# Logits made group by group in three turns over the strips instead of two, with the sums of gathered rows spread further

### What is the reference?

```python
mask = (sequence_ids != 0)[..., None]
gathered = item_embeddings[jnp.clip(sequence_ids - 1, 0)]
seq_emb = jnp.where(mask, gathered, 0.0)
denom = jnp.maximum(mask.sum(axis=1), 1).astype(seq_emb.dtype)
pooled = seq_emb.sum(axis=1) / denom
user_rep = pooled @ W_rec.T + b_rec
retrieved = item_embeddings[retrieved_indices].mean(axis=1)
concat = jnp.concatenate([user_rep, retrieved], axis=1)
gate = jax.nn.sigmoid(concat @ gate_W.T + gate_b)
fused = gate * user_rep + (1.0 - gate) * retrieved
logits = fused @ proj_W.T + proj_b          # (2048, 12500)
```

### What does the change do?

1. The logits go over the strips three times. Turns 0 to 24 are as before (groups 0 and 1, eight blocks). Turns 25 to 49 make the four blocks of group 2, turns 50 to 74 the four of group 3. Strips and biases are loaded, and strips split, 75 times instead of 50. In turns of four blocks `high_strip` of the next strip stands at j = 0 and `low_strip` at j = 1.
2. The dense layers move: group 1's pieces one or two iterations later in pass 3, group 2's from blocks 58 to 77 to blocks 100 to 123, group 3's from 102 to 174 to 160 to 267. Mixes, sums and low parts move with them.
3. The adds are spread: 26, 52, 126 by the end of passes 1, 2, 3 instead of 34, 68, 140, then two per three blocks instead of one per block.
4. The lanes of blocks 0 and 1 are closed in pass 0 (iterations 36 and 38) instead of at the start of pass 1; in `place_batches` the two lane slots come ahead of the slot that waits for the end of the table's split. POOL's stores, lane gathers and loads get new places in its queue.

```diff
-PIECES_PASS = {0: (7, ..., 18), 1: (27, 28, 29, 30, 31, 32, 33, 34, 35, 36, 37, 38)}
-PIECES_LOGITS = {2: (58, 60, 62, 64, 66, 67, 68, 69, 71, 73, 75, 77),
-                 3: (102, 104, 106, 108, 163, 164, 165, 166, 168, 170, 172, 174)}
-MIX_PASS, SUM_PASS, LOW_PASS = {0: 20, 1: 40}, {0: 23, 1: 43}, {0: 24, 1: 44}
-MIX_LOGITS, SUM_LOGITS, LOW_LOGITS = {2: 79, 3: 176}, {2: 84, 3: 179}, {2: 86, 3: 181}
-ADDS_PASS = (0, 34, 68, 140)
+PIECES_PASS = {0: (7, ..., 18), 1: (28, 29, 30, 31, 33, 34, 35, 36, 37, 38, 39, 40)}
+PIECES_LOGITS = {2: (100, 102, 104, 106, 112, 113, 114, 115, 117, 119, 121, 123),
+                 3: (160, 162, 164, 166, 256, 257, 258, 259, 261, 263, 265, 267)}
+MIX_PASS, SUM_PASS, LOW_PASS = {0: 20, 1: 42}, {0: 23, 1: 45}, {0: 24, 1: 46}
+MIX_LOGITS, SUM_LOGITS, LOW_LOGITS = {2: 125, 3: 270}, {2: 130, 3: 275}, {2: 132, 3: 277}
+ADDS_PASS = (0, 26, 52, 126)
...
         free = deque((group, None) for group in range(LANES * lane, GROUPS))
+        free += [(group, ("lane", 1)) for group in range(lane, LANES * lane)]
         free.append((GROUPS, ("low",)))
-        free += [(group, ("lane", 1)) for group in range(lane, LANES * lane)]
...
-    HALF_BLOCKS = NB // 2
-    LAST = 2 * NS * HALF_BLOCKS
+    GROUP_BLOCKS = G // P
+    TURNS = 3 * NS
+    STEPS = [(t, j) for t in range(TURNS) for j in range(2 * GROUP_BLOCKS if t < NS else GROUP_BLOCKS)]
+    LAST = len(STEPS)
+    def ended(t):
+        return sum(1 for turn, j in STEPS if turn <= t)
+    def group_of_step(t, j):
+        return j // GROUP_BLOCKS if t < NS else t // NS + 1
...
-            return min(len(pl.adds), ADDS_PASS[NG - 1] + max(0, n - 3))
+            return min(len(pl.adds), ADDS_PASS[NG - 1] + max(0, n - 3) * 2 // 3)
...
                 if t >= 2:
-                    sp.wait_ge(logits_moved, HALF_BLOCKS * (t - 1))
+                    sp.wait_ge(logits_moved, ended(t - 2))
...
-                if t == 11:
+                if t == 17:
                     load_pool(3)
...
-                if index == 4:
+                if index == 3:
                     store_lane(0)
                     store_lane(1)
-                    if index == 6 + 2 * turn:
+                    if index == 3 + 2 * turn:
                         gather_lane(2, turn)
-                    if index == 46 + 2 * turn:
+                    if index == 34 + 3 * turn // 2:
                         gather_lane(3, turn)
-                if index == 44:
+                if index == 33:
                     store_lane(2)
-                if index == 80:
+                if index == 59:
                     store_lane(3)
-                if index == 82:
+                if index == 61:
                     load_ret(0)
-                if index == 126:
+                if index == 110:
                     load_ret(1)
-                if index == 214:
+                if index == 212:
                     load_ret(2)
...
-                    if g == 1 and i < LANES:
-                        finish_lane(i)
+                    if g == 0 and i in (36, 38):
+                        finish_lane((i - 36) // 2)
...
-                if j == 3 and t + 1 < 2 * NS:
+                if j == (3 if t < NS else 1) and t + 1 < TURNS:
                     low_strip(t + 1)
...
-                if j == 2 and t + 1 < 2 * NS:
+                if j == (2 if t < NS else 0) and t + 1 < TURNS:
                     high_strip(t + 1)
```

More of the change, by code:

```diff
@@ L405, in _ @@
             store_pool(NG - 1)
-            for t in range(2 * NS):
-                if t + 2 < 2 * NS:
+            for t in range(TURNS):
+                if t + 2 < TURNS:
                     load_strip(t + 2)
-                if t == 11:
+                if t == 17:
                     load_pool(3)
-                if t + 1 < 2 * NS:
+                if t + 1 < TURNS:
                     load_bias(t + 1)
@@ L641, in scale_out @@
             def scale_out(t):
-                half, c = divmod(t, NS)
+                c = t % NS
+                first, last = (0, 2) if t < NS else (t // NS + 1, t // NS + 2)
                 dve.drain()
-                dve.tensor_scalar(out_scale[:, t % 2], fused_unscale[:, 2 * half:2 * half + 2],
+                dve.tensor_scalar(out_scale[:, t % 2, 0:last - first], fused_unscale[:, first:last],
                                   strip_unscale[:, c:c + 1], None, ALU.mult)
@@ L733, in _ @@
             dve.drain()
-            for n in range(LAST):
-                t, j = divmod(n, HALF_BLOCKS)
+            for n, (t, j) in enumerate(STEPS):
                 r, v = divmod(n, ROWS)
@@ L743, in _ @@
                 dve.scalar_tensor_tensor(rows[:, r % ROW_SLOTS, v], logit_ps[n % BANKS][:, 0:W],
[L744 removed]
+                                         out_scale[:, t % 2, j // GROUP_BLOCKS:j // GROUP_BLOCKS + 1], bias[:, t % 2],
                                          ALU.mult, ALU.add).then_inc(logits_moved, 1)
@@ L755, in _ @@
                 dense_step(n, MIX_LOGITS, SUM_LOGITS, LOW_LOGITS)
-                if n == NS * HALF_BLOCKS - 1:
+                if t + 1 in (NS, 2 * NS) and n + 1 == ended(t):
                     dve.drain()
-                    scale_out(NS)
+                    scale_out(t + 1)
                     dve.drain()
@@ L852, in store_rows @@
             def store_rows(r):
-                t, q = divmod(r, HALF_BLOCKS // ROWS)
-                half, c = divmod(t, NS)
-                first = half * HALF_BLOCKS + q * ROWS
+                t, j = STEPS[r * ROWS]
+                c = t % NS
+                first = group_of_step(t, j) * GROUP_BLOCKS
                 act.wait_ge(logits_moved, ROWS * (r + 1))
@@ L907, in _ @@
             for s in range(ROW_SLOTS):
-                act.wait_ge(rows_stored[s], 16 * len(range(s, 4 * NS, ROW_SLOTS)))
+                act.wait_ge(rows_stored[s], 16 * len(range(s, LAST // ROWS, ROW_SLOTS)))
         @block0.tensor
@@ L1004, in sum_strip @@
             def sum_strip(c):
-                wait_sums_read(c, 1 if c == 0 else 2 if c < 12 else 3 if c < 24 else 4)
+                wait_sums_read(c, 1 if c == 0 else 2 if c < 18 else 3)
                 pe.wait_ge(strip_squared, c + 1)
@@ L1010, in make_logits @@
             def make_logits(n):
-                t, j = divmod(n, HALF_BLOCKS)
-                half = t // NS
+                t, j = STEPS[n]
+                g = group_of_step(t, j)
                 if j == 0:
                     pe.wait_ge(strip_low, t + 1)
-                if j % 4 == 0:
-                    pe.wait_ge(fused_low, 2 * half + j // 4 + 1)
+                if j % GROUP_BLOCKS == 0:
+                    pe.wait_ge(fused_low, g + 1)
                 if n == 0:
@@ L1020, in make_logits @@
                     pe.wait_ge(logits_moved, n - BANKS + 1)
+                at_user = (g % 2 * GROUP_BLOCKS + j % GROUP_BLOCKS) * P
                 for k in range(KH):
                     for at, (f, w) in enumerate(((0, 0), (0, 1), (1, 0))):
-                        last = pe.matmul(logit_ps[n % BANKS][:, 0:W], fused[half][:, f, k, j * P:(j + 1) * P],
+                        last = pe.matmul(logit_ps[n % BANKS][:, 0:W], fused[g // 2][:, f, k, at_user:at_user + P],
                                          strip_parts[:, t % 2, w, k, :],
```

10 lines of the change are left out of this document (5 added, 5 removed).

### What does the profiler show before the change?

The page is one execution under the profiler, slowest core; times in us unless marked ns, Lnnn a source line. Parts: engine busy times, 40 slices in busy tenths (PEclk is TensorE's granted clock), DMA queues, the critical chain, the costliest instruction groups (busy, mean ns, idle before and its releaser), DMA issues. The chain is left out here.

```text
span 2324.9 us, 31173 instructions
## 1 busy us (share of the span) xinstructions
PE 2145.5 (92%) x12548; PEld 1093.0 (47%) x12548; DVE 1491.9 (64%) x1701; ACT 715.5 (31%) x947; POOL 1149.0 (49%) x830
## 2 busy tenths in 40 slices
PE   5669999987999989999998878998899999999999
PEld 4545554544555544444443433443344444444444
DVE  8998998866878764452786755876725444444343
ACT  6856775443435433232311111211112110011110
POOL 5673551888648886776488875878400000000000
PEclk9569999999999999999999989999999999999999
DMA  8998995999769999897788885988824544444452
GB/s 304 333 202 275 308 324 201 268 247 239 245 209 242 254 241 377 272 329 258 234 294 287 282 287 179 318 295 285 275 93 155 172 158 165 172 162 158 162 173 110
DMA packets 205197, 554.76 MB, mean 239 GB/s; under 512 B 20992, under 2 KB 104192, under 8 KB 201728
## 3 DMA queue, kind: packets, MB, share of 16 engines
q0 software_dynamic: 77632, 218.16, 34.5%
q1 hardware_dynamic: 74624, 232.21, 28.4%
q10 hardware_dynamic: 52800, 102.41, 11.9%
HBM read 416.21 MB, written 136.48 MB: 238 GB/s over the span
## 5 line engine op out<-in xcount | busy, mean ns | idle before, releaser
L950 PE MATMUL pooled_ps<-mid,ring 128*128 128x512 f16 x3136 | 743.6, 386 | 18.6 <-DVE mid L581 7.9
L437 POOL DMA_INDIRECT gathered<-emb,ret_rows x452 | 572.5, 1267 | 218.3 <-issue 132.5
L950 PEld LDWEIGHTS pooled_ps<-mid,ring 128*128 128x128 f16 x3136 | 296.8, 99 | 340.6 <-issue 49.4
L743 DVE SCALAR_TENSOR_TENSOR ring<-pooled_ps,out_scale,counts 128x500 f32<-128x500 f32 x320 | 235.4, 737 | 339.6 <-PE pooled_ps L1023 335.2
L1023 PE MATMUL pooled_ps<-counts,keys 128*128 128x500 f16 x1920 | 427.8, 380 | 24.0 <-DVE ring L743 18.5
L459 POOL DMA_INDIRECT gathered<-emb,ret_rows x184 | 345.9, 1880 | 142.4 <-DVE keys L558 78.0
L1023 PE MATMUL pooled_ps<-counts,mid 128*128 128x500 f16 x1920 | 411.8, 374 | 0.0
L556 DVE TENSOR_TENSOR row_hots<-pair_columns,keys 128x2048 f16<-128x2048 f16 x256 | 312.8, 1222 | 78.9 <-PE count_ps L932 76.4
L932 PE MATMUL count_ps<-keys,row_hots 128*128 128x98 f16 x4096 | 283.6, 226 | 83.5 <-DVE keys L558 68.5
L598 DVE TENSOR_TENSOR gathered<-gathered 128x1024 f32<-128x1024 f32 x196 | 240.3, 1226 | 173.8 <-DMA gathered<-emb,ret_rows 159.2
L932 PEld LDWEIGHTS count_ps<-keys,row_hots 128*128 128x128 f16 x4096 | 253.4, 108 | 164.8 <-DVE keys L558 82.4
(11 more groups left out here) (96 smaller groups left out, 1018.3 us busy)
## 6 DMA issues: line engine op xcount, KB each, us to landing
logits<-ring ACTq DMA_DIRECT2D x100, 1000.0 KB, 6.0
ring<-emb_parts SPq DMA_DIRECT2D x147, 512.0 KB, 5.6
counts<-proj_t SPq DMA_DIRECT2D x50, 1000.0 KB, 5.5
counts<-emb SPq DMA_DIRECT2D x14, 1792.0 KB, 10.5
mid<-emb SPq DMA_DIRECT2D x49, 512.0 KB, 7.2
emb_parts<-ring SPq DMA_DIRECT2D x49, 512.0 KB, 5.8
counts<-proj_b SPq DMA_DIRECT2D x50, 250.0 KB, 3.6
gathered<-emb,ret_rows POOLq DMA_INDIRECT x652, 6.0
```

The lines of the kernel that those rows point to most:

```text
L437: pool.indirect_dma_start(slots[group][:, a], None, source, column(block, r * SLOT + a))\
L743: dve.scalar_tensor_tensor(rows[:, r % ROW_SLOTS, v], logit_ps[n % BANKS][:, 0:W], out_scale[:, t % 2, j // 4:j // 4 + 1], bias[:, t % 2], ...
L950: last = pe.matmul(pooled_ps[:, m], ring_v[:, p % RING, c, part, m * P:(m + 1) * P], cvt[:, p % CVT, c], start=(i == 0 and c == 0 and part ...
```

### What were the times without the change?

| | us |
|---|---|
| median of 3 runs | 2323.01 |
| lowest and highest | 2322.44, 2327.87 |
| the profiled execution | 2326.6 |
| its span, first to last instruction | 2324.9 |
| mean granted PE clock in it | 0.957 |

### What was predicted before the run?

PE was taken as the floor, with short gather supply above it. 2324.9 - 45 - 76 + 1 + 2 + 3 + 1 + 4 = 2215 us span; + 1.7 - 3.6 gave 2213 us, forecast 2198 to 2230, range with most of partial relief 2198 to 2255.

### What happened to the run time?

The edit saved 4.9% of the run time.

The changed kernel takes 2210.99 us (median of 8 runs, 2208.86 to 2212.86) against 2323.75 for the one before, measured beside it (median of 8): ratio 0.9512, 95% interval 0.9497 to 0.9527. The forecast was 2213, in a range from 2198 to 2255. The profiled execution took 2210.3 us with a span of 2208.5.

The account below looks back on a forecast made before the run.

Parts of the forecast that it names:

- -45: Pooling passes one and two: sums due later remove both stalls of PE on the hots, 45 us.
- The count by rates: Passes one and two: loss from the pace of pooling matmuls in stalled against unstalled stretches, 29 and 20 us.
- the one by iterations: Passes one and two: loss counted iteration by iteration against the repeating 4.2 to 5.0 us, 27 and 18 us.
- +2: Pass three: wait for group 1's retrieved rows, 2 us (0 to 8), where a 1.53 us wait stood.
- My supply sum for batch 131: Pass three: batch 131, needed by the 126th sum, lands at 237 + 6 us and is due at about 247.
- -76, +3, +1 and +4: Logits: blocks 0 to 199's loss goes (-76); waits at group 2's mix (+3), transfers (+1), group 3's mix (+4).
- the stalls for DVE go, and so does the 14.4 us wait: Logits, first turn: PE's stalls for DVE and its 14.4 us wait for group 2's rows both vanish, within -76.
- The 2 us: Logits, twelve turns with gathers: at 365 GB/s wanted, the 358 GB/s rule would cost 2% of 117 us.
- Relief only in part: Passes stay gather-bound or the first turn keeps half its loss: 2258, 2251, or 2235 with half of the first; chance 0.20.
- Rival 4: Gather supply: a slot not free when POOL wants it, so time stays at 2323; chance 0.04 including anything else near no change.
- Slower gathers: First logits turn: busier DVE slows POOL's gathers to 2.2 us on average, +116, 2329 us, no gain; chance 0.04.
- Strips that don't keep up: Four-block turns: strip loads cost time from 16 us landing on; at 21.5, 138 us more, 2351 us; chance 0.06.

### Why was the prediction right?

**What bounds it.** PE's floor by stage, and the gather supply above it. In the logits this is shown: one expression that restores one sum per block brings back 63 us. In the passes, restoring the sums together with the lanes and POOL's places brings back 27 and 20; the lanes alone are worth nothing, but the sums and POOL's places were not tried apart.

**The passes.** Taken at -45, measured -48.8. The count by rates (29 and 20) was the right one of my two, not the one by iterations (27 and 18). The run with the third turn alone bears out the reason, supply: DVE's waits for gathers return with PE's. One reading was too mild: "34 sums asked for 7.4 us against 7.4, no slack" divides the stalled pass. In the 224.4 us that the pass takes without stalls, 34 sums ask for one per 6.6 us, and at 7.4 us each they need 252, just about what the pass then took (253.7, and 251.3 with the third turn alone). The lanes, which I described as part of the cure, are not: that step was priced at +1, and the head start that I credited them with serves nothing.

**Pass three.** +2 was taken for group 1's rows; no wait came, the pass is 0.9 shorter. My supply sum for batch 131 held.

**The logits.** -76, +3, +1 and +4, together -68, measured -68.9. The total is right, its inner story was not: the step "the stalls for DVE go, and so does the 14.4 us wait" counts as separate causes what was in the main one. The runs give 63 to 65 us for the pace of the sums with those waits out of the way or down to 3.5 us, where I had left 45 for it. The waits left at the two mixes were sized the wrong way round: group 2's was taken at 3 and is worth 4.5 (571.8 against 567.3 us when it goes), group 3's at 4 and is worth 2.1 (538.6 against 536.5). The price of 1 for transfers in the second turn was not needed: one strip was 8.4 us late for ScalarE, and PE did not wait for it.

**The third turn.** Free, as worked out: slack 1.8 us against 1.9, DMA share 0.65 in the last turn as predicted. The 358 GB/s per core of the Trainium skill (HBM Reference, Specifications) is there the share of a core when both cores of a pair stream, and a core alone is said to measure well above it. I had applied it to a core that runs alone. The traces agree with what it says of a core alone: from 1660 to 1760 us the changed kernel moved 361 GB/s with PE busy 100 of 100 us, and with two more loads the core moved 396 over 240 us. The 2 us did not arise.

**The rivals.** Relief only in part did not come; it takes sums that are due too early, as in the run with one per block (2274). Rival 4 was half right on the mechanism: slots are not free when POOL wants them, for some 180 us of waiting in the first turn, but DVE never ran out of gathers for it. Slower gathers: the slowing is real in the traces, 0.14 us a gather in the first turn, but the mean was 1.16 us and the limit 1.84. The lock that the prediction took from the Trainium skill (SBUF, "SBUF: two separate sides") is told there of DVE's two-port modes; these adds, by the same section, have no two-port mode and, reading two inputs from SBUF, contend only with a GpSimd instruction that reads SBUF. The runs show the slowing and not what causes it. Strips that don't keep up begin only between one and two more loads a turn.

**The number.** That the forecast of 2213 us lies 2 us from the median is in part luck. The sum gave a span of 2215 us, and 2208.5 was measured: the change gained 6.5 us more than summed (3.8 in the passes, 2.9 in pass three, 0.9 in the logits, less 1.1 in pass zero). The step from span to median hid most of it: I took 1.9 us off, from one profiled execution of the kernel before that was 3.6 us above its median, while the changed kernel's median is 2.5 us over its profiled span.

### What carries over to other kernels?

Where a queue's supply is short against the work that consumes it, compare rates over the whole stretch, not the waits: a long wait elsewhere may be time in which the queue catches up, and its removal gained only some 7 of 20 us here. The rate itself can change with the load (1.31 us a gather beside one sum per block, 1.16 beside two per three). Stretch the consumption over more of the bound engine's work, even if that costs extra transfers, as long as each engine's share per period still fits; the period with its slack can be worked out from the rows and was right to 0.1 us. When an in-order engine waits for another, look at what stands behind that wait, and move the waiting instruction rather than the work it waits for.

### What did the runs show of the hardware?

- A gather's issue on POOL took 1.16 us beside full adds on DVE, two per three blocks, and 1.02 beside small ones (1.36 and 0.98 in the second turn); with one full add per block it took 1.31, while DVE's own add stayed at 1.226 us in the kernel before and the changed one alike.
- One core moved 396 GB/s through its DMA queues over 240 us, at a DMA share of 1.04.
- Waits of PE of up to 4.6 us, 48.7 us in all, scattered over the first 200 blocks, went with a granted clock of 0.97 of full (2.4 GHz) over 635 us with one sum per block; in the changed kernel, with one wait of 3.16 us and one of 0.9, the same stretch has 1.00. PE was also busy 18.0 us longer there with the same work (586.6 against 568.6), so such waits cost more than their own length.
